# An attention block and a ternary FFN on eight cores: new order of the first loads, of the passage between the two stages, and of one ScalarE step in the FFN

**Profile.** One profiled execution on the slowest core, in us unless ns is written; L12 is line 12 of the kernel. 1 busy time (PEld: TensorE's weight loads), 2 busy tenths in 40 slices (PEclk: granted clock), 3 DMA queues, 4 the chain that ended last, 5 costly groups with the idle time before them and its releaser, 6 DMA issues.

```text
span 3095.0 us, 58634 instructions; the slowest of 8 cores (3083.2 to 3095.0 us)
## 1 busy us (share of the span) xinstructions
PE 2942.0 (95%) x20482; PEld 1431.6 (46%) x20482; DVE 2373.4 (77%) x4032; ACT 1655.2 (53%) x1942; POOL 415.1 (13%) x1096
## 2 busy tenths in 40 slices
PE   4899999999959999999999999999999999999997
PEld 2444444444424444444444444444444444444443
DVE  2588888888677778777777877777787787778774
ACT  2688799999854444443444444344444434444442
POOL 3111111111001111111111111111111111111110
PEclk9999999999979999999999999999999999999999
DMA  9888777776761111111111111111111111111100
GB/s 150 193 238 229 209 196 198 192 208 189 181 214 33 40 35 38 48 35 35 47 40 35 38 48 35 35 47 40 35 38 48 36 35 46 41 35 38 46 15 28
DMA packets 283810, 268.16 MB, mean 87 GB/s; under 512 B 216064, under 2 KB 230400, under 8 KB 281088
## 3 DMA queue, kind: packets, MB, share of 16 engines
q1 hardware_dynamic: 230992, 148.47, 17.3%
q10 hardware_dynamic: 27648, 75.51, 8.4%
q0 software_dynamic: 24880, 40.42, 6.3%
HBM read 197.21 MB, written 75.50 MB: 88 GB/s over the span
## 4 chain that ended last, share of the span: by engine, by line
PE 57%; DVE 25%; issue 8%; ACT 6%; DMA 2%; DVEq 1%; POOL 0%; ACTq 0%; SPq 0%; POOLq 0%
PE pj L378 14%; PE pF L516 12%; PE pH L502 11%; PE pj L389 7%; PE pY L429 7%; DVE gq L851 5%; DVE hb L829 3%; PE pG L484 3%; DVE zb L791 2%; DVE yb L770 2%; DVE fb L781 2%; ACT gT L606 2%; DVE bnz L796 1%; DVE bny L772 1%; ACT hb L667 1%
## 5 line engine op out<-in xcount | busy, mean ns | idle before, releaser
L502 PE MATMUL pH<-w,uT 128*128 128x512 fp8e4 x4096 | 969.2, 380 | 12.4 <-DVE hb L829 10.9
L516 PE MATMUL pF<-w,gT 128*128 128x512 fp8e4 x4096 | 965.9, 379 | 3.6 <-DVE fb L758 3.6
L667 ACT ACTIVATE hb<-hb 128x512 f32<-128x512 f32 x512 | 320.6, 626 | 1089.0 <-DVE hb L829 1088.9
L516 PEld LDWEIGHTS pF<-w,gT 128*128 128x128 bf16 x4096 | 400.6, 98 | 486.2 <-issue 4.5
L829 DVE SCALAR_TENSOR_TENSOR hb<-pH,two,b1b 128x512 f32<-128x512 f32 x512 | 380.5, 744 | 284.1 <-PE pH L502 276.5
L502 PEld LDWEIGHTS pH<-w,uT 128*128 128x128 bf16 x4096 | 390.6, 98 | 438.2 <-issue 16.9
L378 PE MATMUL pj<-tT,wq 128*128 128x512 bf16 x2048 | 481.1, 384 | 13.9 <-DVE vn L711 6.4
L834 DVE TENSOR_REDUCE gm<-hb 128x1 f32<-128x512 f32 x512 | 346.6, 677 | 22.9 <-ACT hb L667 22.9
L606 ACT ACTIVATE gT<-pG,mmag 128x1024 bf16<-128x1024 f16 x256 | 282.6, 1104 | 82.0 <-PE pG L484 82.0
L378 PEld LDWEIGHTS pj<-tT,wq 128*128 128x128 bf16 x2048 | 189.5, 99 | 227.9 <-issue 26.4
L389 PE MATMUL pj<-wq,tT 128*128 128x512 bf16 x1024 | 232.3, 379 | 3.0 <-ACT qT L543 1.5
(11 more groups left out here) (98 smaller groups left out, 2880.4 us busy)
## 6 DMA issues: line engine op xcount, KB each, us to landing
wst<-w1T ACTq DMA_DIRECT2D x64, 512.0 KB, 6.6
wst<-w2T ACTq DMA_DIRECT2D x64, 512.0 KB, 6.4
xb<-x SPq DMA_DIRECT2D x64, 512.0 KB
out<-fb SPq DMA_DIRECT2D x64, 512.0 KB
xs<-x POOLq DMA_DIRECT2D x120, 256.0 KB, 6.9
vscr<-vn SPq DMA_DIRECT2D x128, 128.0 KB, 6.5
vh<-vscr SPq DMA_DIRECT2D x128, 128.0 KB, 7.1
oscr<-oT SPq DMA_DIRECT2D x16, 1024.0 KB, 8.7
```

What stands on the lines that cost most here:

```text
L502: ins = t.matmul(pH[:, n % 3, :], uT[b % 2][:, et, :], w1[:, et, 512 * ch:512 * ch + 512], start=(et == 0), stop=(et == 7))
L516: ins = t.matmul(pF[:, 512 * half:512 * half + 512], gT[c % 2][:, kt, :], w2[:, kt, 512 * half:512 * half + 512], start=(kt == 0), stop=(k ...
L667: s.activation(hb[:, 512 * c:512 * c + 512], hb[:, 512 * c:512 * c + 512], ACT.Gelu).then_inc(SM["gE"], 1)
```

**Starting point.**

| | before |
|---|---|
| time, median of 3 runs | 3096.26 us (3094.16 to 3096.51) |
| profiled execution | 3096.53 us, span of the slowest core 3095.0 us |
| spans of the 8 cores | 3083.2 to 3095.0 us |
| TensorE busy | 2942.0 us, 95% |
| VectorE busy | 2373.4 us, 77% |
| ScalarE busy | 1655.2 us, 53% |
| GpSimd busy | 415.1 us, 13% |
| idle of TensorE ahead of the transpositions of g (L484) | 28.5 us |
| one FFN round | 33.8 us |

**Task.**

```python
def _L0_attn_ref(x, Wqkv, bqkv, Wo, bo):          # H = 16 heads of D = 64
    qkv = x @ Wqkv.T + bqkv
    qkv = qkv.reshape(b, n, 3, h, d).transpose(2, 0, 3, 1, 4)
    q, k, v = (qkv[0], qkv[1], qkv[2])
    energy = jnp.einsum('nqhd,nkhd->nhqk', q, k)  # q and k run over the 16 heads of one row
    ...
    out = jnp.einsum('nhql,nlhd->nqhd', attention, v)
    return out.reshape(b, n, e) @ Wo.T + bo

def bitlinear(x, w, b):                            # int8 rows, ternary weights
    xq = act_quant(rmsnorm(x))
    wq = weight_quant(w)
    return jnp.einsum('bsd,fd->bsf', xq, wq) + b

# the FFN
    h = bitlinear(x, w1, b1)                       # 1024 -> 4096
    h = jax.nn.gelu(h, approximate=False)
    return bitlinear(h, w2, b2)                    # 4096 -> 1024

# the whole
    x = x + _layernorm(attn(_layernorm(x)))
    x = x + _layernorm(ffn(_layernorm(x)))
```

**Patch.** At the start GpSimd requests all six weight blocks before anything else, and SyncE requests row blocks 4 to 7 (on a semaphore of their own); the identity for the later transpositions is loaded after them. In the passage the second output projection comes a slot earlier, the steps of the FFN chain come between `soft_a` and `soft_b` (around the exponential), and `y_add(1)` moves there out of the first round. The first GELU no longer waits for the stores of the attention output; only the first evacuation of g does. In the first two rounds `proj_y` comes ahead of `turn_u`. In every round `abs_z` comes behind GELU 3 and the evacuation of the first g part.

```diff
@@ sync_prog
-            sp.dma_start(out=idh[:], in_=dih).then_inc(SM["idL"], 16)
...
+            for T in range(4, 8):
+                sp.wait_ge(SM["tNm"], T - 3)
+                for p in range(2):
+                    sp.dma_start(out=xs[T - 4][64 * p:64 * p + 64, :], in_=x_pair(T)[p]).then_inc(SM["xF%d" % (T - 4)], 16)
+            sp.dma_start(out=idh[:], in_=dih).then_inc(SM["ihL"], 16)
@@ pool_prog
-            load_wq(0)
+            for c in (0, 4, 5, 1, 2, 3):
+                load_wq(c)
             for T in range(4):
                 rstd(T)
-            load_wq(4)
-            load_wq(5)
-            for T in range(4, 8):
-                load_x(T)
-            load_wq(1)
-            load_wq(2)
-            load_wq(3)
@@ tensor_prog
+                if s == nt + 2:
+                    proj_y(1)
                 if s == nt + 3:
                     turn_u(0)
-                    proj_y(1)
...
             for it in range(nt + 3):
                 y, b, c, q = it + 1, it, it - 2, it - 1
-                if 2 <= y < nt:
-                    proj_y(y)
                 for ch in range(8):
...
-                if y < nt:
+                if it >= 2 and y < nt:
+                    turn_u(y)
+                if y + 1 < nt:
+                    proj_y(y + 1)
+                if it < 2:
                     turn_u(y)
@@ scalar_prog
             def evac_g(q, part):
+                if q == 0 and part == 0:
+                    s.wait_ge(SM["oF"], 16 * nst)
...
-                if sl == nt + 2:
+                if sl == nt + 1:
                     abs_z(0)
...
-            s.wait_ge(SM["oF"], 16 * nst)
...
                 for c in range(8):
-                    if c == 3 and y < nt:
-                        abs_z(y)
                     if 0 <= b < nt:
                         s.wait_ge(SM["hE"], 8 * b + c + 1)
                         s.activation(hb[:, 512 * c:512 * c + 512], hb[:, 512 * c:512 * c + 512],
                                      ACT.Gelu).then_inc(SM["gE"], 1)
                     if 0 <= q < nt and 3 <= c < 7:
                         evac_g(q, c - 3)
+                    if c == 3 and y < nt:
+                        abs_z(y)
@@ vector_prog
+                if s == nt + 1:
+                    z_row(0)
+                    z_stats(0)
+                if s == nt + 2:
+                    v.wait_ge(SM["w8S0"], 16 * 32)
+                    v.wait_ge(SM["w8S1"], 16 * 32)
+                    u_quant(0)
+                if s == nt + 3:
+                    y_add(1)
                 if 0 <= s - LAG_S < nt:
                     soft_b(s - LAG_S)
...
-                if s == nt + 1:
-                    z_row(0)
-                    z_stats(0)
-                if s == nt + 2:
-                    v.wait_ge(SM["w8S0"], 16 * 32)
-                    v.wait_ge(SM["w8S1"], 16 * 32)
-                    u_quant(0)
...
-                if y < nt:
+                if 2 <= y < nt:
                     y_add(y)
```

More of the change, by code:

```diff
@@ L165, in build_program @@
         names += ["xF%d" % i for i in range(4)] + ["xL%d" % i for i in range(4)] + ["wL%d" % i for i in range(3)]
-        names += ["idL", "vW0", "vW1", "w8S0", "w8S1", "cL", "woL", "mskL", "ptZ"]
+        names += ["idL", "ihL", "vW0", "vW1", "w8S0", "w8S1", "cL", "woL", "mskL", "ptZ"]
         names += ["vR%d" % i for i in range(4)]
@@ L435, in turn_u @@
                 t.wait_ge(SM["uR"], y + 1)
+                if y == 0:
+                    t.wait_ge(SM["ihL"], 16)
                 if fill[0]:
@@ L441, in turn_u @@
                 fill[0] += 1
-            t.wait_ge(SM["idL"], 32)
+            t.wait_ge(SM["idL"], 16)
             for T in range(4):
@@ L686, in ln_stats @@
                 i = T % 4
-                if T < 4:
-                    v.wait_ge(SM["xF%d" % i], 32)
+                if T < 8:
+                    v.wait_ge(SM["xF%d" % i], 32 * (T // 4 + 1))
                 else:
-                    v.wait_ge(SM["xL%d" % i], 32 * (T // 4))
+                    v.wait_ge(SM["xL%d" % i], 32 * (T // 4 - 1))
                 own.done(v.bn_stats(bnx[:, i, 0:6], xs[i][:, 0:512]))
```

**Outcome.** Faster: a run takes 0.83% less time than it did.

The changed kernel takes 3070.73 us (median of 10 runs) against 3096.28 us before: 25.6 us less. The ratio is 0.9917 with a 95% interval of 0.9905 to 0.9928. Some executions were disturbed, with a lower granted clock on one half of the chip, and took over 3100 us; the ratios leave them out. The mean granted clock of the profiled executions is the same before and after (0.988 to 0.990 on every core).

The account below looks back on a forecast made before the run. It took TensorE as nearly the bound in the FFN rounds, where most time lies. Rounds 21, passage 7 and start 6 us summed to 34 us off 3096.3, so 3062 us, range 3051 to 3075.

Parts of the forecast that it names:

- the rounds: FFN rounds: Abs put behind the first evacuation of g, 0.34 us in each of some 62 rounds, 21 us.
- the passage with the first two rounds: From attention to FFN: about 5 us from the GELU table load's wait, 2 us from two early projections.
- the start: Start of the kernel: the chain's end, VectorE's second wait for rows, comes only some 6 us earlier, gaining that.
- the Abs' consumer: FFN rounds: a DVE (VectorE) maximum 4 us after the Abs should not notice the Abs coming later.
- the first GELU's freedom from the store of the attention output: Passage: the first GELU's table load waits 5.18 us for that store; the wait goes, about 5 us.
- projections taken ahead of a transposition: Two early projections ahead of the transposition of u hide a 3.5 us projection twice in part: 2 us.
- the chain moved beside the exponential: Passage: the FFN chain moved there only fills DVE (VectorE) pauses of 0.8 us; no gain counted.
- VectorE's wait for row block 4: Start: 15.95 us for rows queued behind two weight blocks; nearly vanishes with row blocks in another queue.
- its wait for row block 8: Start: 15.02 us at 76 to 91 us, stays behind weights and masks, ends the chain some 6 us earlier.
- the way to a slower end: Start: six weight requests served side by side, first block some 36 us late, time 3105 us; slower given 0.04.

**Why the prediction was right, and where a step of it was wrong.**

The forecast was 3062 us with a range of 3051 to 3075; measured were 3070.7, faster by 25.6 us where 34 had been summed. By the means of the 8 cores, the rounds gave 18.8 us (21 forecast), the passage with the first two rounds 7.5 (7 forecast) and the start 0.9 (6 forecast).

**The main cause: the Abs of z no longer stands ahead of GELU 3 and the first evacuation of g in each FFN round.** TensorE had one idle piece per round, 0.34 us ahead of the second transposition of g, because ScalarE did the Abs (1.13 us) while that evacuation was the next thing TensorE needed. With this one edit alone in the kernel before, the time went from 3095.3 to 3078.0 us, ratio 0.9941 (0.9925 to 0.9957). A round went from 33.81 to 33.51 us, as in the whole change, and TensorE's idle time ahead of these transpositions from 28.5 to 9.0 us. The prediction named this mechanism and counted 21 us, 0.34 in 62 rounds; the steps measured 0.31 in 61 rounds, 18.8 us. The edit alone gave 17.3 us of run time. The claim that the Abs' consumer would not notice held too: it starts 2.8 us after the Abs ends (5.4 us before).

**The second part: the passage from attention to FFN.** The prediction gave 5 us to the first GELU's freedom from the store of the attention output and 2 us to projections taken ahead of a transposition. With the wait for the store put back alone the kernel took 3076.0 us, 5.3 more. Up to the Square of the first round the passage went from 69.5 to 63.7 us, and the first two rounds lost 1.7 us more: 7.5 against the 7 of the sum. That the 1.7 us belong to the projections is argued from their size; no run has them alone. The prediction gave the chain moved beside the exponential nothing, and that was right: with the GELU held and the chain still moved, the passage took 70.2 us. The table load of the GELU takes 1.28 us before and after the change; it is reached earlier, not shortened. By the Trainium skill, page "ScalarE: Activation LUTs", section "What ACT_TABLE_LOAD costs", it is about 1283 ns, and the traces agree.

**The step that failed: the start, counted with 6 us.** It said that VectorE's wait for row block 4 nearly vanishes, and that its wait for row block 8 stays the last link and ends 6 us earlier. Of the first wait 6.86 us of 15.95 are left. The second did end earlier (at 84.86 instead of 91.29 us on the slowest cores, 83.5 instead of 88.1 on average). But it was not the last link any more: v of the fourth row block came later, at 105.0 us instead of 102.5, v of the last one only 0.9 us earlier, and with the old start put back the changed kernel took 3069.7 us, not more. What took its place, in order of time:

- The first four row blocks share the DMA with weights now (the fourth at 29.10 us instead of 25.83), and the first projection starts 3.3 us later.
- The weights that the first two slots need come late (a slot is one step of this stage, with v of one row block), although they were requested at 2 to 7 us. TensorE waits 5.17 us for the third weight block until 59.02, and 3.21 us for the fourth until 65.80. From 60 to 70 us its granted clock is 0.50, and 16 matmuls take 6.24 us instead of 3.62. On average the second slot starts at 65.7 us, against 61.6 before.
- ScalarE reaches the fourth slot later for it, and there it requests its first FFN weights and waits for them before it evacuates the rest of k: it has them at 97.1 us instead of 95.2, although row block 8 is there by 83.5. TensorE waits 1.9 to 4.0 us for that evacuation, on every core. In all eight kernels, whatever the start, v of the fourth row block comes 7 to 8.5 us behind these weights; behind row block 8 it comes 14 to 22 us. This link is read from the traces; no run moves that load.

The prediction had taken it for granted that six requests in a row are served one after the other, so that the third is complete first. It had named the opposite as the way to a slower end, with the first block late by 36 us. The truth lies between: the first block was in time, but the third was usable only after 5.29 MB of its queue, with 3 MB in the three blocks.

With the old start but three weight blocks requested ahead of everything, in one queue with the rows, TensorE waited 0.48 us for weights, v of the fourth row block came at 96.7 us instead of 105.0, and the time was 0.9889 (0.9870 to 0.9909) of the kernel before, 3062.7 us. That is some 7 us less than with the old start (0.9914, 0.9900 to 0.9928); the two intervals overlap, and at the end of the projections the mean gain is 3.4 us. So there probably was a gain at the start of about the size forecast, and the order of the requests lost it.

By the Trainium skill, page "DMA: Bandwidth & Descriptors", section "Issuing engines are not separate DMA queues", transfers started by different engines run on the same 16 DMA engines and interleave, and starting them from several engines saves only issue time. The trace agrees with the first part: in the first 59 us of the changed kernel GpSimd's queue moved 5.29 MB and SyncE's 4.61 MB, at shares of 65.4% and 38.2% of the 16 engines. No run here isolates the second part.

**What to carry to other kernels.**

When the busiest engine is idle once per round, look at the engine that releases it and at what it does just before; a step whose result is needed late should not stand between an input that is ready and an output that is awaited. Such an edit was worth its idle piece times the rounds here, no more (18.8 us of a possible 21).

When loads are on the path at a start, requesting everything first is not the same as getting the first things first. Request what the first steps need, in the order of need, and hold back what they don't, but not until the DMA runs half empty: with the other three weight blocks held until 42.95 us, the DMA share fell to 0.57 and TensorE waited 6.8 us for one of them.

Before a gain is put on an earlier wait, follow the path past it. Here another engine's load, requested in program order just where it is needed, ended a few us behind the wait that was shortened.

**What the runs showed of the hardware that was not expected.**

- Requests that stand together in GpSimd's queue do not complete strictly one by one: 5.29 MB had come through it when the third block of 1 MB was usable, with about 1 MB of it at most not weights; with three of the six held back it was 4.00 MB.
- The bytes moved in a stretch do not tell which start is better: from 45 to 75 us the changed kernel moved 146 GB/s at a share of 0.85, the one with three weight blocks early 144 GB/s at a share of 1.16, the kernel before 192 GB/s at 1.13. Why the share is lower with all six blocks requested at once is open; no run here tells it.
- The usual step between two Squares is 33.51 us in all seven kernels that have the new order (median), whatever the start and the passage did: the rounds forget how they were entered.
